# GpSimd makes the rests of the own experts' weights, and ScalarE rounds these weights earlier

## What was changed

GpSimd gets a program that makes every `ring_lo` but that of the first tile, in the order of the tiles; VectorE's `split_weights` and its calls go. In ScalarE's walks the rounding of the weights of tile j+2 stands ahead of the rounding of the hidden tile j. In the shared tiles ScalarE's order stays.

```diff
--- before.py
+++ after.py
@@ -1076,10 +1076,10 @@
                             split_input(GEGLU, 0, 0)
                         else:
                             split_input(SWIGLU, b + 1, 1 - parity)
-                    split_hidden(layer, b, j)
                     coming = ahead(layer, b, parity, j, 2)
                     if coming:
                         split_weights(*coming)
+                    split_hidden(layer, b, j)
                     if layer == SWIGLU and is_at(b, 0) and j == 0:
                         for c in range(CT):
                             keep_first_input(c)
@@ -1102,13 +1102,13 @@
                     if shared_follows(b) and j == TILES[GEGLU] - 1:
 
                         continue
+                    coming = ahead(GEGLU, b, b % 2, j, 2)
+                    if coming:
+                        split_weights(*coming)
                     split_hidden(GEGLU, b, j)
                     step = tx_step(TX_ROUNDED, b, j)
                     if step is not None:
                         split_tx(pair, step)
-                    coming = ahead(GEGLU, b, b % 2, j, 2)
-                    if coming:
-                        split_weights(*coming)
                     if preparing and i // 2 < GEGLU_TILES:
                         if i % 2 == 0:
                             split_shared(i // 2)
@@ -1172,6 +1172,28 @@
                 own_walk(2 * pair + 1)
             split_mix_x(1, LAST)
 
+        @block.gpsimd
+        def _(pool):
+            def split_weights(layer, b, j):
+                s = own_index(layer, j)
+
+                pool.wait_ge(ring_hi_done, own_no(layer, b, s) + 1)
+                if s == 1 and layer == SWIGLU and b == 0:
+
+                    pool.wait_ge(ring_lo_done, 1)
+                slot, _ = raw_place(layer, b, b % 2, s)
+                at = (s % CHUNK) * TILE_W
+                pool.tensor_tensor(ring_lo[:, s % RING, :], raw_chunk[:, slot, at:at + TILE_W],
+                                   ring_hi[:, s % RING, :].bitcast(F32), ALU.subtract).then_inc(ring_lo_done, 1)
+
+            for b in range(BATCH):
+                for j in range(TILES[SWIGLU]):
+                    if b > 0 or j > 0:
+                        split_weights(SWIGLU, b, j)
+            for b in range(BATCH):
+                for j in range(TILES[GEGLU]):
+                    split_weights(GEGLU, b, j)
+
         @block.vector
         def _(dve):
             def routed(instruction):
@@ -1241,15 +1263,6 @@
                 for c in range(CT):
                     split_input_half(layer, b, parity, c)
 
-            def split_weights(layer, b, parity, j):
-                s = own_index(layer, j)
-
-                dve.wait_ge(ring_hi_done, own_no(layer, b, s) + 1)
-                slot, _ = raw_place(layer, b, parity, s)
-                at = (s % CHUNK) * TILE_W
-                rest(ring_lo[:, s % RING, :], raw_chunk[:, slot, at:at + TILE_W], ring_hi[:, s % RING, :])\
-                    .then_inc(ring_lo_done, 1)
-
             def combine_shared(t, half):
 
                 g0, g1, u0, u1 = (shared_raw[:, t % CHUNK, k * P:(k + 1) * P] for k in range(4))
@@ -1326,8 +1339,6 @@
                 dve.wait_ge(p3_done, g + 1)
                 dve.wait_ge(s2_kept, g + 1)
                 dve.tensor_tensor(hidden[:, 2, :], ps_second[:, 0, :], hidden[:, 2, :], ALU.add).then_inc(up_b_done, 1)
-                if t == 0:
-                    split_weights(*ahead(GEGLU, prior, prior % 2, TILES[GEGLU] - 1, 2))
 
                 dve.wait_ge(s5_kept, g + 1)
                 dve.wait_ge(s3_kept, g + 1)
@@ -1443,9 +1454,6 @@
                         add_out(layer, b - 1)
                     if layer == SWIGLU and is_at(b, 0) and j == 0:
                         mask_own(1)
-                    coming = ahead(layer, b, parity, j, 2)
-                    if coming:
-                        split_weights(*coming)
                     if layer == SWIGLU and is_at(b, LAST) and j == 1:
                         normalise()
                     if layer == SWIGLU and j == 3 and b + 2 < BATCH:
@@ -1595,7 +1600,6 @@
             first_tile(slice(CT * P, 2 * CT * P)).then_inc(first_tile_lo, 1)
             first_input(1)
             first_tile(slice(2 * CT * P, TILE_W)).then_inc(ring_lo_done, 1)
-            split_weights(SWIGLU, 0, 0, 1)
             for_samples(lambda b, parity: walk(SWIGLU, b, parity))
             own_walk(0)
             own_walk(1)
```

## The program it belongs to

```python
x = x + x @ (sum_g cond[g] * weight[g] * mask).T + bias
x = x + (silu(x @ Wu[e].T + bu[e]) * (x @ Wg[e].T + bg[e])) @ Wd[e].T + bd[e]      # e = argmax(cond)
x = x + sum_k w[k] * (gelu(x @ gate[k]) * (x @ up[k])) @ down[k] \
      + (gelu(x @ sg) * (x @ su)) @ sd                                             # k = the top 2
x = x + x @ W_base.T + b_base + 2 * sum_e cond[e] * (x @ A[e].T) @ B[e].T
```

## Where the time went without the edit

| | |
|---|---|
| median of 3 runs | 959.27 us (959.27 to 959.54) |
| the profiled execution's own time | 959.5 us |
| its span | 957.7 us |
| granted TensorE clock | 1.00 of full speed |
| VectorE busy | 674.4 us (70%), 1012 instructions |
| ScalarE busy | 536.2 us (56%), 874 instructions |
| GpSimd busy | 0.2 us, 4 instructions |
| chain that ended last | TensorE 99%, DMA 1% |

### Profiler output for the unedited kernel

One profiled execution on the slowest core, in us unless ns is written; L12 is line 12 of the kernel. 1 busy time (PEld: TensorE's weight loads), 2 busy tenths in 40 slices (PEclk: granted clock), 3 DMA queues, 4 the chain that ended last, 5 costly groups with the idle time before them and its releaser, 6 DMA issues.

```text
span 957.7 us, 12315 instructions
## 1 busy us (share of the span) xinstructions
PE 953.8 (100%) x4238; PEld 790.5 (83%) x4238; DVE 674.4 (70%) x1012; ACT 536.2 (56%) x874; POOL 0.2 (0%) x4
## 2 busy tenths in 40 slices
PE   9999999999999999999999999999999999999998
PEld 8888888888888888888888888888888888888887
DVE  6887877778887667766665666766666767665655
ACT  6555555545666665546654555566545545665543
POOL 0000000000000000000000000000000000000000
PEclk9999999999999999999999999999999999999999
DMA  9622222224784431163503223534232235342211
GB/s 343 228 95 77 89 78 88 99 80 141 289 294 169 149 132 66 67 241 132 173 29 119 100 99 102 190 126 149 83 120 74 93 121 198 98 173 93 67 33 45
DMA packets 29917, 123.10 MB, mean 129 GB/s; under 512 B 4384, under 2 KB 5536, under 8 KB 29856
## 3 DMA queue, kind: packets, MB, share of 16 engines
q1 hardware_dynamic: 26544, 110.48, 32.8%
q10 hardware_dynamic: 3312, 11.85, 3.5%
HBM read 108.68 MB, written 13.63 MB: 128 GB/s over the span
## 4 chain that ended last, share of the span: by engine, by line
PE 99%; DMA 1%; SPq 0%; DVE 0%; issue 0%
PE ps_first L496 8%; PE ps_second L497 8%; PE ps_first L497 8%; PE ps_second L496 8%; PE ps_second L498 8%; PE ps_first L498 8%; PE ps_out L497 6%; PE ps_out L496 6%; PE ps_out L498 6%; PE ps_mix L496 5%; PE ps_mix L497 5%; PE ps_mix L498 5%; PE ps_mix L592 3%; PE ps_first L635 3%; PE ps_first L637 3%; PE ps_first L636 3%
## 5 line engine op out<-in xcount | busy, mean ns | idle before, releaser
L1055 ACT ACTIVATE hidden_hi<-hidden 128x512 fp32r<-128x512 f32 x160 | 101.3, 633 | 241.2 <-DVE hidden L1391 178.6
L1218 DVE TENSOR_TENSOR hidden_lo<-hidden,hidden_hi 128x512 fp32r<-128x512 f32 x224 | 154.5, 691 | 79.6 <-ACT hidden_hi L1055 72.2
L1218 DVE TENSOR_TENSOR ring_lo<-raw,ring_hi 128x768 fp32r<-128x768 f32 (+1 forms) x162 | 153.2, 946 | 13.3 <-ACT ring_hi L934 9.2
L1391 DVE SCALAR_TENSOR_TENSOR hidden<-ps_second,top_w,gated 128x512 f32<-128x512 f32 x128 | 96.0, 750 | 77.7 <-PE ps_second L498 76.7
L934 ACT ACTIVATE ring_hi<-raw 128x768 fp32r<-128x768 f32 x159 | 132.3, 832 | 0.0
L1044 ACT ACTIVATE gated<-ps_first 128x512 f32<-128x512 f32 x128 | 76.4, 597 | 57.3 <-PE ps_first L498 56.2
L496 PE MATMUL ps_first<-xs_hi,ring_hi 128*128 128x512 f32 x222 | 86.5, 389 | 0.0
L497 PE MATMUL ps_first<-xs_lo,ring_hi 128*128 128x512 f32 x222 | 86.4, 389 | 0.0
L498 PE MATMUL ps_first<-xs_hi,ring_lo 128*128 128x512 f32 x222 | 86.4, 389 | 0.0
L496 PE MATMUL ps_second<-xs_hi,ring_hi 128*128 128x512 f32 x222 | 86.4, 389 | 0.0
L497 PE MATMUL ps_second<-xs_lo,ring_hi 128*128 128x512 f32 x222 | 86.4, 389 | 0.0
(11 more groups left out here) (231 smaller groups left out, 1939.9 us busy)
## 6 DMA issues: line engine op xcount, KB each, us to landing
raw<-geglu_w_in SPq DMA_DIRECT2D x64, 768.0 KB, 4.3
sides<-sides_kept SPq DMA_DIRECT2D x30, 896.0 KB, 4.6
raw<-swiglu_w_in SPq DMA_DIRECT2D x15, 768.0 KB, 4.4
downs<-downs_kept SPq DMA_DIRECT2D x30, 256.0 KB, 4.6
sides_kept<-sides ACTq DMA_DIRECT2D x8, 896.0 KB, 3.6
out<-x SPq DMA_DIRECT2D x6, 512.0 KB, 4.8
x<-x_in SPq DMA_DIRECT2D x1, 2560.0 KB, 14.6
raw<-shared_w_in ACTq DMA_DIRECT2D x6, 384.0 KB, 5.5
```

The source lines that it names most:

```text
L1055: act.activation(hidden_hi[:, j % 2, :], hidden[:, j % 2, :], ACT.Copy).then_inc(hid_hi_done, 1)
L1218: return dve.tensor_tensor(out_lo, whole, hi.bitcast(F32), ALU.subtract)
L1391: last = dve.scalar_tensor_tensor(out=to, in0=second, scalar=top_w[:, b, k:k + 1], in1=gate, op0=ALU.mult, op1=ALU.mult)
```

## Timing with the edit

The kernel now needs 1.6% more time.

| | before | after |
|---|---|---|
| median | 959.27 us (959.14 to 959.54, 5 runs) | 974.34 us (973.85 to 976.0, 5 runs) |
| ratio to before | | 1.016, 95% interval 1.0149 to 1.0171 |
| the profiled execution's span | 957.7 us | 974.0 us |
| VectorE busy | 674.4 us, 1012 instructions | 641.8 us, 853 instructions |
| GpSimd busy | 0.2 us | 299.8 us |

The kernel became slower by 15.1 us in the medians. These lines of the page of after answer to the earlier trace rows: first the busy times, then the chain of waits by engine, then the costliest groups (busy, mean ns of one, idle before).

The account below looks back on a forecast made before the run. The prediction took TensorE to bound the kernel, so only a later operand could move the end. It added 1 us of start and about 3 us of exclusion, forecasting 963 us, range 959.3 to 971.

Parts of the forecast that it names:

- TensorE bounds the kernel, so nothing can be gained: Whole kernel: TensorE is busy 953.8 of 957.7 us, so a lighter VectorE gains almost nothing; faster was given 0.02.
- GpSimd's time, up to 1.9 us for a rest: Each of 159 full rests moved to GpSimd: assumed up to twice VectorE's about 0.95 us, so 1.9 us.
- The start pays about 1 us: Rest of tile 1, for which TensorE's weight load already waits 0.21 us: 1.9 us instead of 0.95 costs about 1 us.
- In the third SwiGLU tile the hidden rest is blocked, 0.9 us in seven or eight samples: If two-SBUF-operand instructions of both engines exclude each other, hidden rest ends at 71.3; 6 to 7 us in all; chance 55%.
- I expect it to bite only in part: 1 us of start plus about 3 us: Start and SwiGLU's third tile: the exclusion, given 55%, was counted at about 3 us, beside 1 us of start.
- The exclusion: VectorE and GpSimd instructions with both operands in SBUF shut each other out, holding a port exclusively; chance 55%.
- more where the input's rests queue behind as well: SwiGLU's third tile: the exclusion's 6 to 7 us would grow if the input's rests also queue; no size given.
- Ring tiles are two tiles ahead, so GpSimd's time is hidden in the steady state: Steady state: a ring tile is made two tiles ahead, so 1.9 us on GpSimd is hidden, but not at the start.

## Afterwards

### Why the prediction missed the size

The main cause of the slowdown is that GpSimd's and VectorE's instructions exclude each other when both read two SBUF tiles. With GpSimd writing the same tiles without reading, the changed kernel took 961.15 us instead of 974.34: 13.2 of the 15.1 us hang on the reads. What that run still lost lies at the start, where the rest of tile 1 comes late: 1.65 us there, with a slower fill, and 1.16 us in the changed kernel.

- **TensorE bounds the kernel, so nothing can be gained.** Right. Before, TensorE had 0.2 us of gaps from 18 us to the end. VectorE gave up 152.1 us of work and no version was faster than before.
- **GpSimd's time, up to 1.9 us for a rest.** Right: 1.88 us on average, 1.85 in the median. The Trainium skill, GPSIMD Engine Reference, "Performance versus the Vector engine", led to an estimate of 1.7 us; the trace has 0.15 us more in the median.
- **The start pays about 1 us.** Nearly: 1.16 us for the late rest of tile 1, and another 0.36 us because the next GpSimd rest held the first hidden rest for 1.92 us.
- **In the third SwiGLU tile the hidden rest is blocked, 0.9 us in seven or eight samples.** Right to a tenth of a microsecond. Rounding the weights first puts GpSimd's rest (74.33 to 76.18 in one sample) right ahead of the hidden rest, which ended at 76.73 and not 0.69 us after its issue at 74.81. The stall was 0.91 us in seven samples, 6.4 us.
- **"I expect it to bite only in part: 1 us of start plus about 3 us."** This is the step that failed. The exclusion had been given 55%, and its price of 6 to 7 us was then halved instead of being taken as one of two cases. The halving was not the larger part: the full price would have given about 967 us, still 7 short. What stood behind it ("more where the input's rests queue behind as well") got no number, and that was the larger part. The exclusion bit in full and twice: the second GpSimd rest held the next sample's input rests, 2.93 us for two instead of 1.28, and the gate product lost another 0.91 us in the same seven samples, again 6.4 us. The sum of the stalls in the profiled execution is 1.5 (start) + 6.4 + 6.4 + 1.0 (GEGLU near 300 us) = 15.3 us. That execution took 16.4 us more than the one before; of the rest 0.2 us was lost ahead of 18 us, and 0.9 us is not placed. By the medians the loss was 15.1 us, and no trace shows which stalls are shorter there. The range ended at 971.
- **Ring tiles are two tiles ahead, so GpSimd's time is hidden in the steady state.** Right for the changed kernel but for the start, and too broad as a rule. In SwiGLU's third tile VectorE finished that rest at most 0.37 us before its use. With ScalarE's new order alone, VectorE making all rests, the kernel took 963.01 us against 959.46, losing 0.39 us there in seven samples. With GpSimd alone, ScalarE's order as before, it took 977.01 us. So ScalarE's move costs 3.6 us by itself and gives back 2.7 us once GpSimd makes the rests.

That the reads do it, and not a late result, was shown from two sides. A GpSimd subtraction of the same shape on a tile of its own, for which no one waits, made the kernel with ScalarE's new order 31.1 us slower (963.01 to 994.10 us). And with GpSimd writing only, in ScalarE's old order, the kernel took 963.17 us instead of 977.01. The memsets that stood for the rests took 2.34 us and 1.80 us per tile, near the subtraction's 1.88 but not equal to it, so the split between late result and exclusion is good to about half a microsecond and no better. No run has GpSimd read SBUF without computing, so what is shown to hold VectorE is a subtraction with its reads, against fills that only write.

The Trainium skill, SBUF — State Buffer, "Who interferes with whom", says that a VectorE instruction with two SBUF inputs contends with a GpSimd instruction that reads SBUF and not with one that only writes it. The traces agree: in the changed kernel hidden rests took 934 ns on average and 1.92 us where GpSimd's subtraction had started ahead of them, and 691 ns on average beside a GpSimd that only wrote and without any.

### What to carry to other kernels

Before work goes from VectorE to GpSimd, list the VectorE instructions that read two SBUF tiles in the same stretch, and add GpSimd's whole duration to the one that TensorE needs next; then do it again for the instruction behind it. Where such a mechanism is likely, predict the time of each case in full and let the range reach the worse one, rather than half of its price. TensorE at 100% of the span gained nothing from a lighter VectorE, and each operand's slack has to be read at its tightest tile (0.37 us here), not in the typical one.

### What the runs showed of the hardware

- A blocked instruction is recorded as busy, not as idle: VectorE's busy time held 119.5 us that were waiting. A group's mean that grows while its shape stays (tx rest, 682 to 1881 ns) is the sign.
- The one that starts first runs undisturbed, and the other waits for its end. GpSimd first: 1.85 us, and the hidden rest ended 0.55 us after it. VectorE first: the GpSimd rest took 2.21 us. With both engines queued the turn went by the order of issue: a second GpSimd rest begun at 76.32 waited for the hidden rest (issued at 74.81), took 2.11 us, and held the input's rest issued at 76.66.
- An instruction with one operand in PSUM was not held. With GpSimd making the rests and ScalarE in its old order, 51 such VectorE instructions started while a GpSimd rest was running and each took 0.75 us, their time in the kernel before; of 45 with both operands in SBUF none took less than 1.04 us.
- GpSimd's subtraction 128x768 took 1.85 us in the median with two different tiles and 1.47 us with one tile as both operands and result, and a memset of that size 0.74 us.
- Of the 119.5 us of waiting on VectorE only 13 to 14 us reached the end; the rest was absorbed by slack (in one GEGLU tile of the kernel before the hidden rest ended at 404.61 and was needed at 406.35).
